# Eight-core state-space, attention and expert kernel: two gate products regrouped in the TensorE order, ScalarE's gate copies behind two decays, and dummy transposes ahead of some B rows

**Trace summary.** One profiled execution on the slowest core, in us unless ns is written; L12 is line 12 of the kernel. 1 busy time (PEld: TensorE's weight loads), 2 busy tenths in 40 slices (PEclk: granted clock), 3 DMA queues, 4 the chain that ended last, 5 costly groups with the idle time before them and its releaser, 6 DMA issues. The chain is left out here.

```text
span 1688.4 us, 22966 instructions; the slowest of 8 cores (1668.4 to 1688.4 us)
## 1 busy us (share of the span) xinstructions
PE 1302.2 (77%) x8412; PEld 513.6 (30%) x8412; DVE 1362.0 (81%) x1720; ACT 1010.7 (60%) x1729; POOL 868.5 (51%) x435
## 2 busy tenths in 40 slices
PE   5467686776776776776777547779999999987996
PEld 2122232332331332322322212413333333324664
DVE  3698998998998998998998999488889888822113
ACT  3667667768668667668668546207777677771110
POOL 3477787887877887887887888130000000000000
PEclk9696696896997996996996758759999999997987
DMA  3142242242341232242322323297211111000000
GB/s 83 40 82 58 50 101 64 66 116 65 75 107 64 76 107 64 75 107 65 75 95 68 78 94 101 93 231 222 63 38 25 33 38 38 1 1 1 0 0 13
DMA packets 59296, 117.09 MB, mean 69 GB/s; under 512 B 8088, under 2 KB 32032, under 8 KB 57648
## 3 DMA queue, kind: packets, MB, share of 16 engines
q1 hardware_dynamic: 58176, 113.33, 26.3%
q0 software_dynamic: 432, 1.57, 0.3%
q10 hardware_dynamic: 576, 0.72, 0.2%
HBM read 94.89 MB, written 20.71 MB: 68 GB/s over the span
## 5 line engine op out<-in xcount | busy, mean ns | idle before, releaser
L656 DVE TENSOR_TENSOR_SCAN mamba_hs<-m_bank,mamba_carry,mamba_dBx 128x512 f32<-128x512 f32 x512 | 621.7, 1262 | 25.8 <-issue 22.1
L538 POOL TENSOR_TENSOR mamba_hc<-mamba_hs,mamba_c_rows 128x2048 f32<-128x2048 f32 x128 | 589.8, 4608 | 80.3 <-DVE mamba_hs L656 50.7
L931 ACT ACTIVATE m_bank<-mamba_delta,mamba_a_neg 128x512 f32<-128x512 f32 x512 | 352.4, 690 | 287.2 <-DVE mamba_hs L656 285.3
L1560 ACT ACTIVATE attention_probs<-attention_bank 128x512 f32<-128x512 f32 x512 | 267.7, 603 | 134.9 <-PE attention_bank L1649 134.9
L642 DVE TENSOR_TENSOR mamba_dBx<-m_bank,mamba_dx 128x1536 f32<-128x1536 f32 (+1 forms) x128 | 247.5, 1933 | 21.8 <-PE m_bank L1175 21.7
L1197 PE MATMUL m_bank<-mamba_hc,mamba_ident 32*32 32x512 f32 x4096 | 174.6, 713 | 85.5 <-POOL mamba_hc L538 84.9
L1658 PE MATMUL attention_bank<-attention_kst,attention_qst 96*128 96x512 bf16 x512 | 205.0, 404 | 16.6 <-DMA attention_kst<-k_scratch 14.7
L1649 PE MATMUL attention_bank<-attention_qst,attention_kst 99*128 99x512 bf16 x512 | 193.3, 386 | 3.4 <-ACT attention_probs L1560 3.0
L1521 POOL COPY attention_vh<-attention_vtok 128x512 f32<-128x512 f32 x16 | 9.7, 612 | 353.3 <-PE attention_bank L1672 342.3
L1589 DVE TENSOR_REDUCE attention_mx<-attention_bank 128x1 f32<-128x512 f32 x256 | 160.1, 683 | 20.3 <-PE attention_bank L1658 20.3
L1589 DVE TENSOR_REDUCE attention_mx_early<-attention_bank 128x1 f32<-128x512 f32 x256 | 163.1, 684 | 14.0 <-PE attention_bank L1658 10.4
(11 more groups left out here) (212 smaller groups left out, 1642.5 us busy)
## 6 DMA issues: line engine op xcount, KB each, us to landing
mamba_c_rows<-rows_scratch SPq DMA_DIRECT2D x64, 512.0 KB, 5.0
mamba_b_rows<-rows_scratch SPq DMA_DIRECT2D x80, 256.0 KB, 6.4
k_scratch<-mamba_k_parts SPq DMA_DIRECT2D x48, 128.0 KB
attention_kst<-k_scratch SPq DMA_DIRECT2D x16, 384.0 KB, 4.9
mamba_xin<-in_x SPq DMA_DIRECT2D x8, 512.0 KB, 7.3
src_scratch<-mamba_srcc SPq DMA_DIRECT2D x8, 512.0 KB, 2.6
attention_kst<-k_scratch SPq DMA_DIRECT2D x16, 256.0 KB, 5.7
attention_vtok<-v_scratch SPq DMA_DIRECT2D x1, 4096.0 KB, 23.3
```

The lines of the kernel that those rows point to most:

```text
L538: nc.gpsimd.tensor_tensor(hc[:, u % 2, 0:tiles, :], hs[:, u % 2, 0:tiles, :], c_rows[:, n % C_SLOTS, u % C_GROUP:u % C_GROUP + 1, :].broad ...
L656: nc.vector.tensor_tensor_scan(hs[:, u % 2, ct, :], bank[:, DA_BANKS[n % 2], :], dBx[:, u % 2, ct, :], carry[:, u % NS, ct:ct + 1], ALU.mu ...
L931: nc.scalar.activation(bank[:, DA_BANKS[n % 2], :], delta[:, c % 2, ct, :], ACT.Exp, scale=a_neg[:, ct, s:s + 1]).then_inc(dA_ready, 1)
L1560: nc.scalar.activation(probs[:, n // 2 % NP, n % 2, :], bank[:, SCORES + n % RING, :], ACT.Exp, scale=float(HD) ** -0.5).then_inc(exp_done, 1)
```

**Timings so far.**

| what | value |
|---|---|
| median of 3 runs | 1708.23 us (1677.54 to 1778.87) |
| the profiled execution's own time, and its span | 1690.12 us, 1688.4 us |
| VectorE busy in the span | 1362.0 us (81%) |
| TensorE matmul busy | 1302.2 us (77%) |
| ScalarE busy, GpSimd busy | 1010.7 us (60%), 868.5 us (51%) |
| VectorE's scans waiting with releaser "issue", 60 to 1080 us | 22.1 us, 17 times |
| VectorE's dBx product waiting for the B row, 60 to 1080 us | 21.7 us, 19 times |
| TensorE's granted clock in 510 to 520, 520 to 530, 530 to 540, 540 to 550 us | 0.58, 0.50, 0.72, 0.96 |

**Reference program.**

```python
xz = jnp.einsum('bld,ed->ble', xn, in_proj_w)
x_ssm, z = jnp.split(xz, 2, axis=-1)
...
dt, B, C = jnp.split(xp, [DT_RANK, DT_RANK + D_STATE], axis=-1)
delta = jax.nn.softplus(jnp.einsum('blr,dr->bld', dt, dt_proj_w) + dt_proj_b)
...
dA = jnp.exp(d_t[:, :, None] * A[None, :, :])
h = dA * h + (d_t * x_t)[:, :, None] * B_t[:, None, :]
y_t = jnp.einsum('bds,bs->bd', h, C_t)
...
y = y * _silu(z)
```

**Patch.** The third gate product moves from TensorE's unit 12 to unit 13, and there the third and fourth stand together ahead of both groups of source transposes (before, the first group stood ahead of the fourth product). On ScalarE the copy of the first gate product moves behind the third decay of unit 12, and the copy of the third moves behind the second decay of unit 13. Ahead of the B rows of states 10 to 14, eight transposes of the identity are written into the bank that the B row then overwrites.

```diff
@@ -128,6 +128,7 @@
 TILES = NCH * STEPS
 STATES = NCH * NS
 LAST = CT - 1
+THIN_STATES, FILL = (10, 11, 12, 13, 14), 8
 VECTOR_ALONE = 0, 3, 9, 11, 14, 15
 
 
@@ -971,8 +972,6 @@
                     keep_state(u - 1)
                 if s == 12 and back:
                     sources(c - 1, 0, 1)
-                if s == 13:
-                    gate_input(c, 2, SIDE)
                 if s == 14 and back:
                     source_rows(c - 1, 1, SIDE)
 
@@ -1003,10 +1002,10 @@
                     step_value(c + 1, 3, SIDE)
                     decayed(c + 1, 2)
                     decayed(c + 1, 3)
-                if s == 12:
-                    gate_input(c, 0, SIDE)
                 if s == 12 and back:
                     sources(c - 1, 1, 2)
+                if s == 13:
+                    gate_input(c, 2, SIDE)
                 if s == 13 and back:
                     source_rows(c - 1, 0, SIDE)
                 if s == 13 and front:
@@ -1020,6 +1019,8 @@
                     decay(n + 2)
                 if s == 12 and back:
                     sources(c - 1, 2, 3)
+                if s == 12:
+                    gate_input(c, 0, SIDE)
                 if s == 14 and back:
                     keys(c - 1, 0, SIDE)
                 if s == 15 and back:
@@ -1172,6 +1173,9 @@
                     pe.wait_ge(z_ready, CT * c + 2 * (state - 13))
                 if state == 0 and c >= 2:
                     pe.wait_ge(k_biased, KT * (c - 1))
+                if state in THIN_STATES:
+                    for n in range(FILL):
+                        nc.tensor.transpose(bank[:, ROW, 0:P], ident[:, :], ident[:, :])
                 nc.tensor.matmul(bank[:, ROW, :], select[:, state, :], b_parts[:, c % 2, :],
                                  start=True, stop=True).then_inc(rows_ps, 1)
 
@@ -1321,11 +1325,11 @@
                 if s == 12:
                     gate_input(c, 0, SIDE)
                     gate_input(c, 1, ROW)
+                if s == 13:
                     gate_input(c, 2, SIDE)
+                    gate_input(c, 3, ROW)
                 if s == 13 and back:
                     source_rows(c - 1, 0, SIDE)
-                if s == 13:
-                    gate_input(c, 3, ROW)
                 if s == 13 and back:
                     source_rows(c - 1, 1, SIDE)
                 if s == 14 and back:
```

**Effect.** New time over old: 1.0187, so slower.

| | value |
|---|---|
| median after | 1708.12 us (1701.36 to 1801.6, 4 runs) |
| median before, with one more run than stood above | 1692.88 us (1671.67 to 1778.87, 4 runs) |
| ratio after / before | 1.0187, 95% interval 1.0101 to 1.0273 |
| span of the profiled execution | 1709.9 us |

What follows compares the result with a forecast made beforehand. VectorE was taken to bound the state-space stage. 22 us lost against 8 times 1 to 4, likeliest 2, gained made about 6 us slower; from between profiled 1690 and median 1708, plus 6, it said 1704 us, range 1680 to 1728.

Steps and rivals of the forecast that it cites:

- The dummies, put at 1.3 us and only against the row of state 14: TensorE, ahead of state 14's B row: eight dummies take about 1.3 us, by the 0.63 us of four like them.
- The dummies lift the clock: Units 10 to 13: up to 4 us a chunk gained if the dummies lift the clock, 1 us if it stays low.
- The copies and the third product give back 1 to 4 us a chunk, likeliest 2: Units 12 and 13: copy out of the decay's way, one product out of the row's; gains 8 times 1 to 4 us.
- The cause named for the gain: Unit 12: third scan 2.46 us late, as ScalarE stands 2.71 us at the first gate product's copy, the decay behind it.
- this return: State 14's B row: a good part of the 3.0 us a chunk returns as a wait for the row.
- The step sizes wait about 4.0 us in place of 0.3, 22 us in six chunks: VectorE's step sizes, in six chunks with both neighbours: about 4.0 us wait instead of 0.3; six times 3.7 lost, 22 us.
- its cause: TensorE: source transposes stand behind the fourth product, which waits for the dBx product; 6.5 us chain, 2.5 hidden by scans.
- The strongest way to the other side: Units 10 to 13: dummies hold the full clock, all 4 us a chunk return; 15 us faster, near 1685.

**Why the prediction failed on the size of the move.**

**Outcome and main cause.** The forecast was 6 us slower, at 1704 us. The median came at 1708.12 us, within the stated 1680 to 1728, but that was luck: the base, 1690 to 1708 us, was taken too high, as the kernel before also ran in 1671.67 and 1677.54 us. By the ratio of the two kernels the change is 1.9% slower (1.0101 to 1.0273), about 31 us, five times the 6 us of the sum. Over six of the eight chunks the changed kernel took 25.1 us more (773.2 against 748.1). Two delays of VectorE make this, about half each, and in the traces they add. The eight dummy transposes ahead of five B rows, which VectorE's dBx products wait for, make 13.7 us: without them the six chunks took 759.5 us, the whole kernel 1.0088 of before. The other 11.4 are the order of TensorE's products, which makes ScalarE's softplus late and VectorE's step sizes with it: the third gate product one unit later gives 7 (1.0042 alone), the fourth ahead of the source transposes about 5 more. The dummies are the main cause of the miss, as the late softplus was forecast and they were not. Their share of the whole time is less sure than how they act: put alone into the kernel before, they cost 13.5 us over six chunks in the trace, but 1.0047 (1.0017 to 1.0077), about 8 us, by the timed runs.

**The dummies, put at 1.3 us and only against the row of state 14: the step that failed.** At the half clock eight of them take 1.97 us (at full clock 1.06), and at two other places they stand straight on VectorE's path. TensorE frees itself for the row of state 13 only behind two step-size products (3.75 us) and a state sum (2.01 us), and VectorE was already waiting 1.43 us there before the change; now it waits 3.22 us, and 1.34 us for the row of state 12, which used to be in time. That is 3.1 us a chunk. Over six chunks the waits for B rows fell from 31.9 to 15.3 us when the dummies alone were taken out of the changed kernel: the waits for the rows of states 12 and 13 fell by about 8 us each, and those for the row of state 14, the one place that the prediction charged, did not fall (4.8 us with dummies, 5.6 without). The 1.43 us were to be read in the trace before, and were left out of the sum.

**The dummies lift the clock: it did not happen where it was needed.** The gain of up to 4 us a chunk needed the full clock in units 10 to 13. The granted clock of three stretches of ten microseconds from unit 10 on was 0.67, 0.50 and 0.69 after, 0.58, 0.50 and 0.72 before. 0.50 is 1.2 GHz, the lower of the two levels, and in it the step-size products took 3.75 us as before. The Trainium skill, "TensorE: Matmul & The Clock Gate", Part 4: PE-mode transpose, says of the full clock that it doesn't engage for transposes, as they don't count as busy in the same way. The 0.50 around the dummies of state 12 agrees with that, though it doesn't prove it, as the same place read 0.50 without them; no run here put matmuls in their place, so whether those would have lifted it stays open.

**The copies and the third product give back 1 to 4 us a chunk, likeliest 2: nothing came back.** Over six chunks that was 12 us. The late step sizes alone are 21.7 of the 25.1 us lost, so all the rest of the change added 3.4 us. Without the dummies the new order did give back about 10 us (11.4 lost, with step sizes that waited 21.5), and the dummies took that and more. The cause named for the gain was wrong all the same: with the first copy alone behind its decay the kernel took 0.9992 of before (0.9976 to 1.0007). The stop of 2.46 us before a scan vanished, and 1.07 us came back as a wait for the next decay and 1.87 us more as a wait for the row of state 14 (2.42 in place of 0.55). The prediction named this return, and then counted a gain all the same. What sets the time of that row is TensorE's unbroken chain, product after product from the step values to the row; ScalarE's stop only overlapped it. Taking the third product out of the chain does bring the row earlier (waits for B rows 10.2 us in place of 16.6 over six chunks), but costs more one step later. In no run was the copy of the third product moved without the product.

**The step sizes wait about 4.0 us in place of 0.3, 22 us in six chunks: right in size.** The trace shows 4.09 us, and 24.5 us over the six chunks that the forecast meant (21.7 over the six from the first chunk on, which has no source transposes). The step was added up as it came: the fourth product 1.98 us, the transposes 0.60, then copy, table load 1.28 and softplus 2.00. The Trainium skill, "TensorE: Matmul & The Clock Gate", "Architectural detail: the array is 16× 32×32, not 1× 128×128", calls ScalarE's queue strictly first in, first out. The trace agrees: ScalarE stood 2.43 us at the copy of the transposes, and the next decays waited behind it and the softplus, until 556.85 us.

**But its cause was told only by half.** It was laid to the fourth product alone. With the transposes put back ahead of it the step sizes still waited 2.48 us a chunk, and with nothing but the third product moved 2.22 us: the source transposes go into the bank that the third product fills, so they can't start before its copy.

**The strongest way to the other side**, the full clock through units 10 to 13 and 15 us gained, failed with the clock.

**What the sum looks like with measured terms**, over six chunks: step sizes +21.7, B rows +15.3 (31.9 against 16.6), scans by issue, those where the trace shows no releaser, -14.6 (3.3 against 17.9), together +22.4 of the 25.1 us. The forecast had the first term and gave back 16 over all eight chunks; in truth the second and the third cancelled. The remaining 2.7 us were not traced to a wait.

**What to carry to other kernels.**

A wait at one engine is a gain only if nothing else arrives at the same time: before it is counted, follow the next wait behind it to its own chain, here the B row that then came 2.42 us late, and count only the difference. Work put in "idle" time ahead of a product is free only where its reader isn't already waiting; look at each place for the reader's wait. Of five places here, one where the reader already waited 1.43 us and one where it had been just in time cost about 8 us each over six chunks. And when a product moves behind its neighbours, follow the bank that it occupies to the next one who needs it, as well as its own reader.

**What was not expected of the hardware.**

Eight back-to-back float32 transposes of 128x128 took 1.97 us at the half clock and 1.06 us at the full one, about 0.25 and 0.13 us each; the four source transposes of the same size took 0.63 us, at the higher clock, and scaled to eight (1.26 us) were too low an estimate for the stretch where they mattered. The granted clock of the ten microseconds around the dummies of state 12 still read 0.50, with TensorE busy 8.06 us of them; the same place before read 0.50 with 7.71 us.
